# One attention layer and one expert layer in a fused kernel: diagonal probabilities summed on GpSimd, expert weights held stationary, stacks filled by two queues

## The chip, the cores and the metric

The kernel runs on one core of a Trainium2 chip (trn2). The metric is the device time of one execution, in microseconds (us). Five engines work side by side and meet at semaphores: TensorE (PE, matmuls), ScalarE (ACT), VectorE (DVE), GpSimd (POOL) and SyncE (SP, which issues transfers). ACT and POOL issue transfers too.

## What is computed

x is 2048 tokens of 128 channels. The reference, cut to what matters:

```python
# attention, 16 heads of 8 channels, relative positions
term1 = einsum('bhqd,bhkd->bhqk', Q, K)
term2 = einsum('bhqd,kd->bhqk', Q, r)                 # r: sinusoids
term3 = einsum('hd,bhkd->bhk', u, K)[:, :, None, :]
term4 = einsum('hd,kd->hk', v, r)[None, :, None, :]
scores = (term1 + term3 + _rel_shift(term2 + term4)) / sqrt(dk)
attn = softmax(scores, axis=-1)
x = _layernorm(x + einsum('bhqk,bhkd->bqhd', attn, V).reshape(B, S, -1) @ Wo + bo)
# mixture of experts, 2 of 8 per token, 512 hidden channels
topv, topi = top_k(x @ router_w.T + router_b, 2); gates = softmax(topv)
for e in range(8):                                    # a scan
    w = sum(gates * (topi == e), axis=-1)
    h = silu(x @ gate_w[e].T) * (x @ up_w[e].T)
    acc = acc + (h @ down_w[e].T) * w[..., None]
x = _layernorm(x + acc)
```

_rel_shift makes a score depend on query minus key: keys at or before the query take one row of the shifted matrix, keys two or more behind it another, and the key just behind it takes none.

## The kernel before, in words

**Prologue (0 to 100 us).** PE projects queries, keys and values in four chunks of 512 tokens (`keys`, `queries`, `swapped_queries`, `take_high`, `take_middle`, L697 to L727), ACT and DVE split queries (split[0]), turned queries (split[1]) and keys (split[2]) into three bf16 parts each. Per head these parts are stacked into four operands, q_low, k_low, q_up and k_up ("low": keys up to the query; "up": keys behind it), by transfers inside the SBUF: 6 for the keys, 12 for the first half of the queries and 12 for the other half of head 0, then 18 for head 1, all issued by SP (`stack_keys`, `stack_queries`, `stack_turned`, L641 to L658; called at L670 to L682). POOL issues the constants' transfers, 19 later ones among them (L1022). `values(c)` (L756) projects chunk c to v_nxt (channels in partitions) and v_rows (tokens in partitions), for which ACT's copies signal a_row (L926, L928); `next_scores` (L771) forms the scores of the key just behind each query, from the product nxt that POOL makes (L1026), and DVE copies them out (L992).

**First items.** The softmax needs each query's largest score, so a head's scores are formed twice. In the first pass a "max" item is a tile of 128 queries by 512 keys in one of four PSUM banks (PE, L264, L267, L270), which DVE reduces (L428, L431): 68 items a head. Then DVE's chain `dve_maximum` (L408), a "rows" item that turns the result (L299, L445), and two transfers that place it in the operands (`place_maximum`, L556, L561). FIRST_ITEMS (L77) is head 0's 68 items, its rows and LEAD = 12 items of head 1; three of the four `values`, `next_scores`, `side_weights` and six `residual` products stand between the items on PE (L807 to L813). DVE takes the items in the same order (L990).

**Heads (100 to 909 us).** `pe_head` (L382) interleaves, per head, 68 score tiles with the next heads' max items: a group g (four key blocks of 128) is 16 tiles of 128 keys by 512 queries (L338, L341; the "up" side of the diagonal block included) and a 17th with the "low" side of four diagonal blocks (L330). ACT takes the exponential of each tile into a slot of probs (L499). POOL zeroes the wrong half of each diagonal block (L523) and of the 17th tile (L528). `pe_values` (L345) multiplies a key block's four tiles with the values, 4 tiles after its last (LAG); the 17th tile needs four more products of 128 queries (L356). `act_result` (L480) copies a finished head out of pv_ps after tile 5 of the next head, and the next head's first value products wait for that (o_read). Here PE's written order sets the order of the work.

```python
            def pe_values(pe, hd, n):                    # L345
                    for c in range(NC):                  # L355, the 17th tile
                        last = nc.tensor.matmul(bank[32 * c:32 * c + 32, g * P:(g + 1) * P],
                    last = nc.tensor.matmul(bank[32 * c:32 * c + 32, :], v_head[s][:, kb, :], src,
```

**Routing (915 to 947 us).** After the layer norm, DVE finds each token's two experts (L1347 to L1358) and the gates from ACT's exponential (L1365 to L1367), then, when PE's ranking products are done (L1193), each row's slot in 39 blocks of 128 rows of one expert each (L1372 to L1396), the matrices marks (L1400; ACT makes the other half, L1269) and at_col (L1404, 32 of them), which PE multiplies (L1199). DVE turns the sum into row numbers (L1408 to L1414) and block owners (L1419 to L1424).

**Expert blocks (949 to 1087 us).** Per block b: POOL gathers 128 rows of x (`get`, L1161), PE transposes them (`turn`, L1211), ACT keeps them (L1274). PE holds the block's x stationary and streams the 512 columns of the gate weights (L1241) and the up weights (L1247), whose address in wg and wu is read from owner (`expert_of`, L1229). ACT takes silu (L1283), DVE multiplies (L1439); this hid has tokens in partitions, so PE turns it in four pieces (`finish_hidden`, L1218), ACT keeps it (L1278) and PE multiplies with the down weights (`down`, L1226). DVE copies the result (L1432), POOL scatters it (`put`, L1168).

**End (1088 to 1116 us).** SP loads each token's two rows back in four groups (L1145). Per group DVE multiplies by the gates and adds in eight instructions (L1449), then the layer norm: statistics on DVE, root and scaling on ACT (L1294, L1297), store by SP (L1150).

## Time and profile before

| | |
|---|---|
| three runs, median (lowest to highest) | 1118.02 us (1117.55 to 1119.4) |
| the profiled execution's own time | 1117.88 us |
| its span, first to last instruction | 1116.1 us |
| PE busy | 1018.1 us, 91% |
| DVE busy | 833.5 us, 75% |
| ACT busy | 679.4 us, 61% |
| POOL busy | 219.9 us, 20% |
| mean granted TensorE clock | 0.946 of 2.4 GHz |

"Busy" is the time in which an engine had an instruction under way; matmuls are pipelined and overlap, so the distance between the starts of two rows tells what one costs, not its duration. A float32 matmul is two records. The granted clock is 1.00 (2.4 GHz) or 0.50 (1.2 GHz) at a time. In a row of a timeline the first number is the start in us from the span's start, the second how long the merged instructions lasted; then engine, line, instruction, out<-in, shapes, xcount, and in brackets how long the engine had been idle and what ended that.

### The profile page before, as it was taken

What the parts mean: (1) busy time and instruction counts of PE and PEld (TensorE: products, weight loads), DVE (VectorE), ACT (ScalarE), POOL (GpSimd) and SP (SyncE); (2) the same over time, 40 slices, a digit from 0 to 9 for tenths busy, and PEclk for the clock granted to TensorE, in tenths of its full rate; (3) what the DMA queues carried; (4) which work ended last, traced back from release to release, by engine and by line L of the source; (5) the groups of instructions that cost most, each with busy time, mean ns of one, the idle gap of its engine ahead of it and who ended that gap; (6) DMA issues with size and microseconds to landing.
All of it is one profiled execution on the core that took longest, in us unless ns stands there. A gap on an engine that the chain in (4) does not pass through costs nothing. (4 is left out here: it accounts for less than half of the span.)

```text
span 1116.1 us, 19897 instructions
## 1 busy us (share of the span) xinstructions
PE 1018.1 (91%) x6818; PEld 438.6 (39%) x6818; DVE 833.5 (75%) x1593; ACT 679.4 (61%) x1325; POOL 219.9 (20%) x463
## 2 busy tenths in 40 slices
PE   6598999999999999999999999999999962999990
PEld 2253434343434334343434344333433231565650
DVE  5679888888888888888888888888884848222325
ACT  6312777777777777777677776777777743333332
POOL 7100111111111111111111111111111100455540
PEclk9776999999999999999999999999999985899995
DMA  8461020202111020202011020202110015111103
GB/s 220 50 199 45 1 54 1 54 3 53 25 30 41 15 54 2 55 2 53 15 41 38 17 55 1 54 2 53 31 39 11 4 62 205 34 39 41 39 31 115
DMA packets 23241, 52.57 MB, mean 47 GB/s; under 512 B 8460, under 2 KB 10892, under 8 KB 22248
## 3 DMA queue, kind: packets, MB, share of 16 engines
q1 hardware_dynamic: 18056, 42.35, 14.0%
q0 software_dynamic: 3936, 7.62, 2.5%
q10 hardware_dynamic: 1152, 1.35, 0.4%
q8 instruction: 56, 0.92, 0.4%
q14 instruction: 41, 0.34, 0.1%
HBM read 35.30 MB, written 12.98 MB: 43 GB/s over the span
## 5 line engine op out<-in xcount | busy, mean ns | idle before, releaser
L499 ACT ACTIVATE probs<-s_ps 128x512 f32<-128x512 f32 x1088 | 571.1, 604 | 249.7 <-PE s_ps L338 144.0
L428 DVE TENSOR_REDUCE red<-mx_ps 128x1 f32<-128x512 f32 x1024 | 634.7, 683 | 110.2 <-PE mx_ps L270 85.4
L365 PE MATMUL pv_ps<-probs,v_head 128*32 128x512 f32 x2048 | 272.8, 605 | 0.2 <-POOL probs L523 0.2
L267 PE MATMUL mx_ps<-k_up,q_up 111*128 111x512 bf16 (+3 forms) x640 | 225.9, 360 | 16.5 <-DMA q_up<-split 15.1
L338 PE MATMUL s_ps<-q_up,k_up 114*128 114x512 bf16 (+3 forms) x640 | 219.3, 349 | 1.3 <-ACT probs L499 1.3
L264 PE MATMUL mx_ps<-k_low,q_low 96*128 96x512 bf16 (+2 forms) x576 | 201.3, 351 | 3.2 <-DVE red L428 2.5
L341 PE MATMUL s_ps<-q_low,k_low 99*128 99x512 bf16 (+3 forms) x576 | 198.0, 346 | 4.1 <-ACT probs L499 2.0
L523 POOL TENSOR_SCALAR_AFFINE_SELECT probs<-probs 128x128 f32<-128x128 f32 x256 | 75.7, 296 | 613.3 <-ACT probs L499 612.1
L264 PEld LDWEIGHTS mx_ps<-k_low,q_low 96*128 96x128 bf16 x576 | 56.3, 98 | 146.9 <-DVE red L428 112.6
L267 PEld LDWEIGHTS mx_ps<-k_up,q_up 111*128 111x128 bf16 x640 | 63.1, 99 | 92.6 <-DVE red L428 48.8
L1439 DVE TENSOR_TENSOR hid<-sg,s_ps 128x512 f32<-128x512 f32 x39 | 26.8, 688 | 84.7 <-PE s_ps L1247 84.7
L338 PEld LDWEIGHTS s_ps<-q_up,k_up 114*128 114x128 bf16 x640 | 61.7, 98 | 58.1 <-ACT probs L499 10.2
L341 PEld LDWEIGHTS s_ps<-q_low,k_low 99*128 99x128 bf16 x576 | 56.3, 98 | 62.2 <-ACT probs L499 15.5
L365 PEld LDWEIGHTS pv_ps<-probs,v_head 128*32 128x32 f32 x2048 | 40.4, 108 | 93.1 <-ACT probs L499 75.2
L1283 ACT ACTIVATE sg<-s_ps 128x512 f32<-128x512 f32 x39 | 23.3, 597 | 84.8 <-PE s_ps L1241 84.8
L528 POOL TENSOR_SCALAR_AFFINE_SELECT probs<-probs 128x512 f32<-128x512 f32 x64 | 40.6, 634 | 121.5 <-ACT probs L499 121.5
L270 PE MATMUL mx_ps<-mk_up,id_b 128*128 128x128 bf16 x256 | 57.2, 224 | 0.0
L1226 PEld LDWEIGHTS mx_ps<-wd,hid_t 128*128 128x128 f32 x312 | 37.8, 191 | 31.8 <-issue 31.8
L1168 POOL DMA_INDIRECT y_rows<-y_blk,to_row x39 | 38.4, 984 | 54.1 <-DVE y_blk L1432 54.1
L1161 POOL DMA_INDIRECT x_blk<-x_rows,from_row x39 | 37.8, 969 | 49.6 <-DVE past L1419 38.0
L1226 PE MATMUL mx_ps<-wd,hid_t 128*128 x312 | 44.1, 285 | 1.3 <-ACT hid_t L1278 0.8
L431 DVE TENSOR_REDUCE red_d<-mx_ps 128x4 f32<-128x512 f32 x64 | 42.7, 691 | 0.1
(219 smaller groups left out, 730.7 us busy)
## 6 DMA issues: line engine op xcount, KB each, us to landing
o_scratch<-o_head SPq DMA_DIRECT2D x13, 256.0 KB, 3.2
wg<-gate_cols SPq DMA_DIRECT2D x1, 2048.0 KB, 8.1
wu<-up_cols SPq DMA_DIRECT2D x1, 2048.0 KB, 12.5
wd<-down_cols SPq DMA_DIRECT2D x1, 2048.0 KB, 9.3
back<-y_rows SPq DMA_DIRECT2D x4, 512.0 KB, 5.4
q_scratch<-split SPq DMA_DIRECT2D x1, 1536.0 KB, 6.7
r_scratch<-split SPq DMA_DIRECT2D x1, 1536.0 KB, 9.9
k_scratch<-split SPq DMA_DIRECT2D x1, 1536.0 KB, 13.6
```

Source lines behind the costliest of these rows:

```text
L264: last = nc.tensor.matmul(bank[:, 0:left], q_low[s][0:SCORE, t * P:(t + 1) * P], k_low[s][0:SCORE, k0:k0 + left], start=True, stop=True)
L267: last = nc.tensor.matmul(bank[:, left:BANK], q_up[s][0:UP_MAX_ROWS, t * P:(t + 1) * P], k_up[s][0:UP_MAX_ROWS, k0 + left:k0 + BANK], star ...
L270: last = nc.tensor.matmul(bank[:, left:left + P], id_b[:], mk_up[:], start=False, stop=True, skip_group_check=True)
L338: last = nc.tensor.matmul(bank[:, 0:up], k_up[s][0:UP_ROWS, kb * P:(kb + 1) * P], q_up[s][0:UP_ROWS, q0:q0 + up], start=True, stop=True)
L341: last = nc.tensor.matmul(bank[:, up:BANK], k_low[s][0:LOW_ROWS, kb * P:(kb + 1) * P], q_low[s][0:LOW_ROWS, q0 + up:q0 + BANK], start=True ...
L365: last = nc.tensor.matmul(bank[32 * c:32 * c + 32, :], v_head[s][:, kb, :], src, start=(kb == 0), stop=True, skip_group_check=True)
L428: nc.vector.reduce_max(red[:, s, j // NC, j % NC:j % NC + 1], bank, AX.X).then_inc(mx_read, 1)
L431: nc.vector.reduce_max(red_d[:, s, t0:t0 + TPC], bank.rearrange("p (t k) -> p t k", k=P), AX.X).then_inc(mx_read, 1)
L499: nc.scalar.activation(probs[:, n % PER_GROUP], score_bank(hd, n)[:], ACT.Exp, scale=SCALE).then_inc(s_read, 1)
L523: nc.gpsimd.affine_select(out=v, in_=v, compare_op=ALU.is_ge, fill=0.0, base=-2, pattern=[[-1, P]], channel_multiplier=1).then_inc(picked, 1)
L528: nc.gpsimd.affine_select(out=v, in_=v, compare_op=ALU.is_ge, fill=0.0, base=0, pattern=[[0, TPC], [1, P]], channel_multiplier=-1).then_in ...
L1226: last = nc.tensor.matmul(y_ps, hid_t[:, b % 3, f * P:(f + 1) * P], wd[:, bass.ds(base + f * C, C)], start=(f == 0), stop=(f == FB - 1))
```

## The change

Nine things are done together.

1. `pe_scores`: the diagonal "low" tile becomes the first of its group of 17; ACT writes it to a buffer of its own, low_probs. POOL zeroes its wrong half, zeroes the wrong half of the "up" side as before, and adds the two halves (a new instruction per key block). The four products of 128 queries per group are gone. probs has 16 slots for 17.
2. `pe_values` goes by key block and runs 4 tiles after the block's last; the first block of a head no longer has FIRST_LAG's two tiles more.
3. FIRST_ITEMS ends with 4 items of head 1 for 12; the 8 others move into head 0 (FIRST_LEAD).
4. The head's stacks are issued by two queues: the runs of three parts by SP, the two other runs by POOL. The 19 later constants move from POOL to SP, behind these.
5. All four `values` and `next_scores` stand ahead of the first item on PE; ACT's copies of the values stand between its query work (`keep_values`), and ACT copies the next-key scores. POOL makes nxt in four pieces.
6. Routing: POOL makes the second half of marks and at_col 24 to 31; the three gate instructions move behind the owners.
7. Expert blocks: ACT copies the block's gate weights to wg_blk, DVE its up weights to wu_blk (two buffers each); PE holds 128x128 pieces of these stationary and streams the block's x (`project`), so that hid comes out with hidden channels in partitions. `finish_hidden` and ACT's copy hid_t are gone.
8. End: POOL multiplies the first rows by their gate and adds x1, ACT multiplies the second rows, DVE adds the two.
9. Buffers: rest lies in num, id_rw in o_head, neg_b in m_parts; ACT loads the table of the exponential at the start.

Its core (lines that only rename or repeat are left out):

```diff
-FIRST_ITEMS = [("max", 0, j) for j in range(PAIRS)] + [("rows", 0, 0)] + [("max", 1, j) for j in range(LEAD)]
+FIRST_ITEMS = [("max", 0, j) for j in range(PAIRS)] + [("rows", 0, 0)] + [("max", 1, j) for j in range(FIRST_LEAD)]
...
+                pe.wait_ge(s_read, hd.h * TILES + (tile_of(kb, NC - 1) + 1 + NC))
+                pe.wait_ge(picked, hd.h * T + (kb + 1))
+                for c in range(NC):
+                    nc.tensor.matmul(pv_ps[0][32 * c:32 * c + 32, :], v_head[s][:, kb, :], probs[:, (NC * kb + c) % PSLOTS],
+                                     start=(kb == 0), stop=True, skip_group_check=True).then_inc(p_free, 1)
...
+                            nc.gpsimd.affine_select(out=v, in_=v, compare_op=ALU.is_ge, fill=0.0, base=-2,
+                                                    pattern=[[-1, P]], channel_multiplier=1).then_inc(up_picked, 1)
+                            pool.wait_ge(low_picked, group + 1)
+                            pool.wait_ge(up_picked, hd.h * T + kb + 1)
+                            nc.gpsimd.tensor_tensor(v, v, low[:, (i - 1) * P:i * P], ALU.add).then_inc(picked, 1)
...
-                stack_turned(sp, Head(0), 0, S // 2, first_half)
+                stack_turned(sp, Head(0), WIDE_RUN, 0, S // 2, first_half)
...
-                values(0)
+                for c in range(NC):
+                    values(c)
...
+                next_scores()
                 for i, item in enumerate(FIRST_ITEMS):
-                    if i in VALUES_AT:
-                        values(1 + VALUES_AT.index(i))
-                    if i == NEXT_SCORES_AT:
-                        next_scores()
...
                 high_queries(3)
+                keep_values(0)
                 middle_turned(2)
                 middle_queries(3)
+                keep_values(1)
                 high_turned(3)
+                keep_values(2)
                 middle_turned(3)
...
+                wait_keys(pool)
+                stack_keys(pool, Head(0), OTHER_RUNS, more_keys)
...
+                for r in range(VEC_ROWS, ROWS):
+                    nc.gpsimd.tensor_scalar(at_col[:, r], count_cols_sb[:], col_f[:, r:r + 1], None,
+                                            ALU.is_equal).then_inc(in_col_pool, 1)
...
+                def project(o, weights, b):
+                    for f in range(FB):
+                        last = nc.tensor.matmul(o[:, f * P:(f + 1) * P], weights[:, b % 2, f * P:(f + 1) * P],
+                                                x_blk_t[:, b % 3], start=True, stop=True)
...
+                def set_ups(b):
+                    base = dve.value_load(owner[0:1, b:b + 1], min_val=0, max_val=(NE - 1) * FF)
+                    if b >= 2:
+                        dve.wait_ge(u_full, b - 1)
+                    nc.vector.tensor_copy(wu_blk[:, b % 2], wu[:, bass.ds(base, FF)]).then_inc(wu_set, 1)
...
+                    for t in range(t0, t1):
+                        nc.gpsimd.tensor_scalar(back[:, t, 0], back[:, t, 0], gate[:, 0, t:t + 1], None,
+                                                ALU.mult).then_inc(first_by, 1)
+                    nc.gpsimd.tensor_tensor(x1[:, t0:t1], x1[:, t0:t1], back[:, t0:t1, 0],
+                                            ALU.add).then_inc(half_sum, 1)
```

How the order moves at three places of PE's program. First, the end of the prologue, ahead of head 0's first max item, before:

```order
L763 MATMUL pv_ps<-xt,w_sb 128x512 [waits k_low_set,k_middle,pads,k_whole,wv_in,k_high,filled]
L767 MATMUL s_ps<-w_sb,xt 128x128 x4
L267 MATMUL mx_ps<-k_up,q_up 128x512 [waits slot_consts,by_cos,consts,by_sin,first_keys,q_low_set,first_half,q_middle,mx_read,q_whole,q_high]
L270 MATMUL mx_ps<-mk_up,id_b 128x128
L267 MATMUL mx_ps<-k_up,q_up 128x512 [waits mx_read] x3
L763 MATMUL pv_ps<-xt,w_sb 128x512 [waits a_row]
```

and now (L778 and L782 are `values`, L791 is `next_scores`, L270 the first max item):

```order
L778 MATMUL pv_ps<-xt,w_sb 128x512 [waits k_low_set,k_middle,pads,k_whole,wv_in,k_high,filled]
L782 MATMUL s_ps<-w_sb,xt 128x128 x4
L778 MATMUL pv_ps<-xt,w_sb 128x512 [waits a_row]
L782 MATMUL s_ps<-w_sb,xt 128x128 x4
L778 MATMUL pv_ps<-xt,w_sb 128x512 [waits a_row]
L782 MATMUL s_ps<-w_sb,xt 128x128 x4
L778 MATMUL pv_ps<-xt,w_sb 128x512 [waits a_row]
L782 MATMUL s_ps<-w_sb,xt 128x128 x4
L791 MATMUL pv_ps<-of_head_sb,nxt 128x16 [waits by_cos,slot_consts,by_sin,consts,q_low_set,a_row,q_middle,g_prod,q_whole,q_high]
L791 MATMUL pv_ps<-of_head_sb,nxt 128x16 x15
L270 MATMUL mx_ps<-k_up,q_up 128x512 [waits more_half,first_half,mx_read,more_keys,first_keys]
L273 MATMUL mx_ps<-mk_up,id_b 128x128
```

Three rounds of values, each behind a wait on ACT's copies (a_row), and the next-key scores have moved from between the items to ahead of the first.

Second, the end of a group of key blocks within a head, before (L365 value products, L356 those of the 17th tile):

```order
L341 MATMUL s_ps<-q_low,k_low 128x512 [waits s_read]
L264 MATMUL mx_ps<-k_low,q_low 128x512 [waits mx_read]
L341 MATMUL s_ps<-q_low,k_low 128x512 [waits s_read]
L365 MATMUL pv_ps<-probs,v_head 32x512 [waits picked,s_read]
L365 MATMUL pv_ps<-probs,v_head 32x512 x3
L356 MATMUL pv_ps<-probs,v_head 32x128 [waits picked]
L356 MATMUL pv_ps<-probs,v_head 32x128 x3
L267 MATMUL mx_ps<-k_up,q_up 128x512 [waits mx_read]
```

and now (L363 value products):

```order
L349 MATMUL s_ps<-q_low,k_low 128x384
L270 MATMUL mx_ps<-k_up,q_up 128x512 [waits mx_read]
L349 MATMUL s_ps<-q_low,k_low 128x512 [waits s_read]
L363 MATMUL pv_ps<-probs,v_head 32x512 [waits picked,s_read]
L363 MATMUL pv_ps<-probs,v_head 32x512 x3
L267 MATMUL mx_ps<-k_low,q_low 128x512 [waits mx_read]
L349 MATMUL s_ps<-q_low,k_low 128x512 [waits s_read]
L267 MATMUL mx_ps<-k_low,q_low 128x384 [waits mx_read]
```

The block of four products of 128 queries, with its wait on POOL, is gone, and the next instruction follows the 512-query products.

Third, an expert block from the transpose of x on, before (L1218 turns hid, L1233 and L1226 are the owner's load and the down products):

```order
L1211 MATMUL mx_ps<-id_f,x_blk 128x128 [waits x_kept,x_got3]
L1218 MATMUL pv_ps<-id_f,hid 128x128 [waits t_kept,hid_done]
L1218 MATMUL pv_ps<-id_f,hid 128x128 x3
L1247 REGISTER_ALU
L1247 MATMUL s_ps<-wu,x_blk_t 128x512
L1233 TENSOR_LOAD owner
L1233 ISA x2
L1226 REGISTER_ALU [waits y_kept,t_kept]
L1226 MATMUL mx_ps<-wd,hid_t 128x128
```

and now (L1273 is `project`, L1268 `turn`, L1282 `down`):

```order
L1273 MATMUL s_ps<-x_blk_t,wg_blk 128x128 x3
L1268 MATMUL mx_ps<-id_f,x_blk 128x128 [waits x_kept,x_got3]
L1273 MATMUL s_ps<-x_blk_t,wu_blk 128x128 [waits wu_set,hid_done]
L1273 MATMUL s_ps<-x_blk_t,wu_blk 128x128 x3
L1289 TENSOR_LOAD owner
L1289 ISA x2
L1282 ISA [waits y_kept,hid_done]
L1282 MATMUL mx_ps<-wd,hid 128x128
```

The four turns of hid are gone, a product of 512 columns is four of 128 with weights of their own, and `down` waits on hid instead of on ACT's copy of the turned one.

## Rows read from the trace of the kernel before

**Rows 1.** Timeline of PE, prologue and first items (columns as told above)
```profile
40.10 0.59 PE L267 MATMUL mx_ps<-k_up,q_up 111*128 111x512 bf16 x1 [15.06 <-DMA q_up<-split]
...
45.68 1.04 PE L763 MATMUL pv_ps<-xt,w_sb 128*128 128x512 f32 x2
...
60.60 6.85 PE L776 MATMUL pv_ps<-of_head_sb,nxt 128*128 128x16 f32 x32
```
**Rows 2.** Timeline of DVE, first items
```profile
67.92 4.88 DVE L428 TENSOR_REDUCE red<-mx_ps 128x1 f32<-128x512 f32 x8 [5.38 <-PE mx_ps L264]
...
92.74 0.28 DVE L445 CAST m_rows<-mx_ps 48x128 bf16<-48x128 f32 x1 [0.40 <-PE mx_ps L299]
```
**Rows 3.** Timeline of ACT, prologue
```profile
28.50 0.68 ACT L873 ACTIVATE probs<-mx_ps,uv 128x512 f32<-128x512 f32 x1
...
47.66 0.60 ACT L928 ACTIVATE v_rows<-s_ps 128x512 f32<-128x512 f32 x1 [0.29 <-PE s_ps L767]
```
**Rows 4.** Stretch, length, PE, PEld, DVE, ACT, POOL busy, granted clock, DMA share, GB/s
```profile
60.00:65.00 5.00, 5.00 (x24) 4.75 (x23) 2.54 (x5) 0.00 (x0) 0.00 (x0) 0.50 0.49 51
```
**Rows 5.** Timeline of SP, transfers that place head 0's maxima
```profile
93.91 0.74 SPq L561 DMA_DIRECT2D q_up<-m_rows  x1
```
**Rows 6.** Timeline of PE, first score tile of head 0
```profile
99.92 0.31 PE L338 MATMUL s_ps<-q_up,k_up 114*128 114x128 bf16 x1
```
**Rows 7.** Timeline of all engines, a head's change: value products, 17th tile
```profile
303.44 1.06 PE L365 MATMUL pv_ps<-probs,v_head 128*32 128x512 f32 x8
...
304.32 0.40 PE L356 MATMUL pv_ps<-probs,v_head 128*32 128x128 f32 x8
...
304.66 0.39 PE L267 MATMUL mx_ps<-k_up,q_up 111*128 111x512 bf16 x1
...
307.48 0.10 PEld L341 LDWEIGHTS s_ps<-q_low,k_low 99*128 99x128 bf16 x1 [0.46 <-ACT probs L499]
```
**Rows 8.** The same view, last group of a head: POOL's select and value products
```profile
345.71 0.29 POOL L523 TENSOR_SCALAR_AFFINE_SELECT probs<-probs 128x128 f32<-128x128 f32 x1 [2.95 <-ACT probs L499]
...
347.55 1.07 PE L365 MATMUL pv_ps<-probs,v_head 128*32 128x512 f32 x8
...
348.55 0.39 PE L267 MATMUL mx_ps<-k_up,q_up 111*128 111x512 bf16 x1
```
**Rows 9.** Timeline of POOL, prologue
```profile
35.44 3.81 POOL L1026 TENSOR_TENSOR nxt<-probs 128x2047 f32<-128x2047 f32 x1 [8.53 <-DVE split L957]
```
**Rows 10.** Timeline of all engines, routing
```profile
930.30 0.27 PE L1193 MATMUL pv_ps<-picks,ones_b 128*128 128x128 bf16 x1
...
932.09 0.29 DVE L1372 TENSOR_REDUCE count<-pv_ps 128x8 f32<-128x128 f32 x1
...
939.16 5.29 DVE L1404 TENSOR_SCALAR at_col<-count_cols_sb,col_f 128x128 bf16<-128x128 bf16 x32
```
**Rows 11.** Timeline of all engines, one expert block
```profile
1002.58 1.02 PE L1241 MATMUL s_ps<-wg,x_blk_t 128*128 x2
...
1003.55 0.60 PE L1218 MATMUL pv_ps<-id_f,hid 128*128 128x128 f32 x4
...
1003.98 1.02 PE L1247 MATMUL s_ps<-wu,x_blk_t 128*128 x2
...
1004.64 0.97 POOL L1161 DMA_INDIRECT x_blk<-x_rows,from_row  x1 [0.30 <-issue]
1004.99 0.97 PEld L1226 LDWEIGHTS mx_ps<-wd,hid_t 128*128 128x128 f32 x8 [0.81 <-issue]
...
1005.99 1.02 PE L1241 MATMUL s_ps<-wg,x_blk_t 128*128 x2
```
**Rows 12.** Timeline of all engines, last down products and end
```profile
1085.71 1.13 PE L1226 MATMUL mx_ps<-wd,hid_t 128*128 x8 [0.76 <-ACT hid_t L1278]
...
1093.67 1.14 DVE L1449 SCALAR_TENSOR_TENSOR y<-back,gate,x 128x128 f32<-128x128 f32 x4 [6.50 <-DMA back<-y_rows]
...
1111.75 1.65 ACT L1297 ACTIVATE res<-y,shift,rstd 128x128 f32<-128x128 f32 x4 [0.44 <-DVE shift L1318]
```

More of the change, by code:

```diff
@@ L40 @@
 LEAD = 12
+FIRST_LEAD = 4
 MSLOTS = 4
@@ L43 @@
 LAG = 4
-FIRST_LAG = 2
-PSLOTS = PER_GROUP
+PSLOTS = T
+WHOLE = NC * T
 M_OPS = 7
@@ L60, in head_items @@
     if h + 1 < NH:
-        items += [("max", 1, j) for j in range(LEAD, PAIRS)]
+        items += [("max", 1, j) for j in range(LEAD if h else FIRST_LEAD, PAIRS)]
     if h + 2 < NH:
@@ L64, in head_items @@
     if h + 1 < NH:
-        items.insert(PAIRS - LEAD + (MSLOTS if h + 2 < NH else 0), ("rows", 1, 0))
+        items.insert(PAIRS - (LEAD if h else FIRST_LEAD) + (MSLOTS if h + 2 < NH else 0), ("rows", 1, 0))
     if h == NH - 1:
@@ L325, in pe_scores @@
                 bank = score_bank(hd, n)
-                if i == T:
-                    for c in range(NC):
-                        t = TPC * c + g
-                        last = nc.tensor.matmul(bank[:, c * P:(c + 1) * P], k_low[s][0:LOW_ROWS, t * P:(t + 1) * P],
+                if i == 0:
+                    for r in range(TPC):
+                        t = TPC * g + r
+                        last = nc.tensor.matmul(bank[:, r * P:(r + 1) * P], k_low[s][0:LOW_ROWS, t * P:(t + 1) * P],
                                                 q_low[s][0:LOW_ROWS, t * P:(t + 1) * P],
@@ L378, in pe_last_values @@
             def pe_last_values(pe, hd):
-                for m in range(TILES - NC - 1, TILES):
-                    pe_values(pe, hd, m)
+                for kb in range(T):
+                    if tile_of(kb, NC - 1) + LAG >= TILES:
+                        pe_values(pe, hd, kb)
             def pe_head(pe, hd, even):
@@ L1225, in down @@
                     for f in range(FB):
-                        last = nc.tensor.matmul(y_ps, hid_t[:, b % 3, f * P:(f + 1) * P],
+                        last = nc.tensor.matmul(y_ps, hid[:, b % 3, f * P:(f + 1) * P],
                                                 wd[:, bass.ds(base + f * C, C)],
@@ L1399, in _ @@
                 assert k == D_EQ
-                nc.vector.tensor_tensor(marks[:, :, 1, :], in_blk[:],
-                                        ordinals_sb[:].unsqueeze(2).to_broadcast([P, ROWS, BLOCKS]),
-                                        ALU.mult).then_inc(marked, 1)
-                for r in range(ROWS):
+                for r in range(VEC_ROWS):
                     nc.vector.tensor_scalar(at_col[:, r], count_cols_sb[:], col_f[:, r:r + 1], None,
```

332 lines of the change are left out of this document (185 added, 147 removed).

## Prediction

> **What bounds the kernel now.** I read the page's slices first, then the waits over the heads, then the timeline of each stage. In the heads (100 to 909 us) PE is packed: outside the places named below a row starts as soon as the one before has streamed its columns, and DVE and ACT wait for PE. So there a removed PE instruction is worth its start-to-start distance. The other stages are bound otherwise. In the prologue PE waits 15 us for the stacks [rows 1] and then feeds DVE, whose reductions set the pace except where PE is at other products [rows 2]. Routing is one chain on DVE. In the expert blocks PE is packed again. The end is a chain of DVE and ACT. The sum is made against the profiled execution's own time, 1117.9 us (1.8 more than its span; 0.1 under the median of the runs).
>
> **Heads.** A block of value products takes 1.00 us from its start to the next row (347.55 to 348.55) [rows 8]; with the 17th tile's four products behind it 1.22 (303.44 to 304.66) [rows 7]. The change removes 0.22 us, 64 times: 14.1. The last head is partly paced by ACT, but these four count little. Then PE stalls once in each head, 0.46 us at 307.48 for ACT [rows 7]: ACT had put the finished head's copy between two exponentials while PE asked for the next bank. The first block of values now stands one tile earlier, so that PE multiplies during that copy; 15 times about 0.33 (the stall is not as long in every head) are 5.0. What is added: POOL's sum, between ACT's exponential and the values. Its price is bounded from below by the select of the same size, 0.29, and from above by the 2047-column product, 3.81 [rows 9], of which 128 columns are 0.24 and a start. I take 0.35 and 0.1 for the wait ahead of it. The tightest case is the last group, where the select ends at 346.00 and its values start at 347.55 [rows 8]: 1.55 us of cover for 0.45, so nothing. Only at the very end, behind the last tile, does it show, with a whole block of values behind it where four small products were: +0.7. The extra work of POOL hides, as it has 80% idle; if the cover were gone, each of 256 sums would cost PE what is over. Together -18.4 (-19 to -12, the lower end if the stall stays and some sums show).
>
> **Prologue.** Halving SP's chain of stacks does not set the start of the items, as the next-key scores and all values now come ahead of them. ACT's keep_values(0) stands behind high_queries(3), which ran at 28.5 to 29.2 [rows 3]; with two copies more its signal comes at 30.0. One round of values took from 45.68 [rows 1] to 47.66 + 0.60 [rows 3], 2.6 us at the full clock; at half, where PE's part doubles, 4.2. PE has been idle before the first round, so I take 4.2, 2.6, 2.6: 39.4. The next-key scores took 6.85 us [rows 1] at a granted clock of 0.50 [rows 4] (1.2 GHz); at 2.4 GHz, 3.5. First item: 42.9, against 40.1 [rows 1]. Bounds: 41.3 with the full clock throughout, 49.5 with half.
>
> DVE needs 0.61 us an item (4.88 for 8) [rows 2]. From the first item to the end of the copy of the maxima it now takes 93.0 - 40.1 = 52.9 [rows 1, 2], of which 68 x 0.61 = 41.5 are items and 3.2 the chain, PE's first item and the copy, so 8.2 are waits for values, next-key scores and their copy. One of them, 5.38, is seen in [rows 2]. All of these go. The six residual products stay between items, and take longer at half clock than four banks cover: +2 (0 to 5). The maxima are then placed at 42.9 + 44.7 + 2 = 89.6, 3.4 earlier. Head 0 starts 6.9 us after them now (93.0 to 99.9) [rows 6], behind twelve items of head 1. With four it waits for the two placing transfers: issued until 94.65 [rows 5], and about 1.5 to land, so 3.2 after: 3.7 earlier. The 8 items cost PE 0.25 each in head 0, +2.0, and PE, after more idling, runs longer at the half clock, +1.0. Together -4.1 (-10 to +3). POOL's own stack transfers (0.55 us each, 12 of them wanted first, to some 31 us) and SP's constants end before PE asks for them.
>
> **Routing.** DVE's count starts at 932.09; without the gates it starts when the ranking products are done, 930.57 [rows 10]: -1.4. DVE then makes marks (1.46) and 32 at_col (5.29, 0.165 each) [rows 10]; now 24 at_col, 4.0, are done at 3.9 after the block matrix. POOL's half: 1248 columns at the rate of [rows 9] are 2.3, eight columns 8 x 0.29, together 4.7, against 6.7 before; PE follows a little later: -1.5, of which I keep -1.0 (-2 to +2), since POOL may be slower on these.
>
> **Expert blocks.** A block takes 3.41 us (1002.58 to 1005.99) [rows 11]: gate product and turn of x 0.97, four turns of hid 0.43 (1003.55 to 1003.98), up product 0.86 and then 0.15 of waiting for ACT's hid_t (1003.98 to 1004.99), down products 1.00 (to 1005.99). The turns and the wait go: 2.83. The gate and up products become eight records of 128 columns each, the form of the down products, which take 1.00 where 512 streamed columns take 0.86: 3.11 if they take as much. Between the two, 2.95, as the down products carry an address computed per piece (ISA rows in the order) and the new ones none. The copies: on ACT 0.6 (its keep of 512 columns [rows 3] is the nearest), on DVE between 0.3 and 0.7, each with a load of the owner ahead of it. Per block ACT then has some 2.1 and DVE 2.3 us of work, and each copy is made a block ahead (two buffers), behind DVE's result copy: hidden. POOL needs 2 x (0.97 + 0.30) = 2.54 [rows 11]. So 38 x 0.46: -17.5 (-10 to -23). The last block no longer turns hid and waits for its copy (0.76 of idle) [rows 12]: -1.3.
>
> **End.** From the first rows' landing, 1093.67, to the last scaling's end, 1113.40, are 19.7 us [rows 12], 4.5 per group on DVE. DVE now has 0.7 + 2.2 per group, ACT 4 x 0.41 for the second rows, the root, and 1.65 for the scaling [rows 12], 3.9 with its waits: ACT is next in line. Written out for four groups: 17.4. -2.3 (-4 to 0). POOL's 2.3 per group hide.
>
> **Sum:** -18.4 - 4.1 - 1.4 - 1.0 - 17.5 - 1.3 - 2.3 = -46.0: **1072 us**.
>
> **Where the Trainium skill speaks against it.** The trace shows eight loads of 128 weight columns and their products in 0.97 us [rows 11], 0.12 for each pair, hardly more than the product alone (0.107, a quarter of the turns' 0.43). "TensorE: Matmul & The Clock Gate", section "The mechanism", says by contrast that a weight load overlaps a running matmul only when it goes to other rows of the array; by that rule the new form would pay each load. Second, rows of POOL and DVE side by side: no DVE instruction in the blocks before reads and writes SBUF alone, so the trace cannot show a clash. The skill's "SBUF — State Buffer", section "SBUF: two separate sides", says that a float32 copy within SBUF on VectorE locks GpSimd out while it runs, its building of transfer descriptors included; both give a rival.
>
> **Rivals.**
> (a) The loads become the bound: slower than before. If each of the 16 new records per block paid a load of 0.12 (the 0.97 for eight [rows 11]), a block would cost 1.9 more: 39 x 1.9 = 75, so 1147. It decides the sign from 46/(39 x 16) = 0.074 us a record. The down products speak against it, as they have this very form. 3%.
> (b) Another engine bounds the blocks: POOL's two transfers plus DVE's copy of up to 0.7 shut out of its port, 2.54 + 0.7 = 3.24, or ACT and DVE late with owner loads that I have as short. 3.2 a block: +9.5, 1082. For it: no row prices the owner's load on ACT or DVE. 17%.
> (c) The chain of values and next-key scores runs at the half clock: first item at 49.5: 1079. For it: PE's granted clock there is 0.50, and each round is short. 18%.
> (d) The 17th tile's saving turns into waits for POOL's sum, or the stall stays: 12 lost: 1084. Against it: 1.55 us of cover. 6%.
> (e) Blocks at 2.83, the full clock in the prologue: 1072 - 4.6 - 1.6 - 2: 1064. 13%.
> (f) The change doesn't do what it says, one part being without effect, such as POOL's share of at_col coming last: +3. It lies in the forecast's range. The forecast itself, within 4 us: 43%.
>
> **Range.** (c) and (e) lie inside 1061 to 1086, and most of (b); outside are (a), two of (b) and (c) together, and half of (d): under 2 in 10. A measurement of this kernel can tell about 0.2% from no change, 2.2 us. All cases but (a) are faster by more: faster 0.96, within 0.2% 0.01, slower 0.03.
>
> **What would show it.** Value block to next row 1.00 everywhere and no PE row of 128-query values; no 0.46 stall at a head's first block; POOL's sum ending over 0.5 us ahead of PE's values. First max item near 43 us, next-key scores 3.5 or 6.9 us long, first score of head 0 near 93. Gate products' starts 2.95 apart, with PE and not POOL without idle time; POOL's transfers 0.97 long still. DVE's statistics of the last layer norm waiting for ACT's second rows. The forecast is wrong if the blocks stand at 3.2 or more, if the first item comes after 47, or if PE shows waits for POOL in the heads.

## The result, and the profile after

The changed kernel takes 1086.66 us (median of 4 runs, 1085.98 to 1087.62) against 1117.94 of the kernel before on the same chip: a ratio of 0.972, with a 95% interval of 0.970 to 0.974. The forecast was 1072, its range 1061 to 1086. It is 31 us faster where 46 were forecast, and the time lies just above the range. The profiled execution took 1085.98 us, 1.8 more than its span.

The page's parts 1 and 5 (engines; then groups with count, busy time, mean ns, idle time ahead):

```profile
span 1084.2 us, 20291 instructions
...
PE 986.6 (91%) x6602; PEld 456.0 (42%) x6618; DVE 850.0 (78%) x1594; ACT 686.3 (63%) x1342; POOL 367.6 (34%) x764
...
L363 PE MATMUL pv_ps<-probs,v_head 128*32 128x512 f32 x2048 | 273.6, 606 | 2.1 <-POOL probs L537 1.5
...
L537 POOL TENSOR_TENSOR probs<-probs,low_probs 128x128 f32<-128x128 f32 x256 | 117.5, 459 | 39.8 <-POOL probs L533 39.8
```

POOL's sum took 0.46 us where 0.35 was forecast. By this list PE's value products waited for it for 1.5 us in all, 1.24 of them ahead of the very last block. A further 0.11 us in each head shows only in the distances between rows (below); otherwise the sum hides, as forecast.

The prologue is where the forecast broke. Timeline of PE, DVE, POOL, ACT and SP (start, length, engine, line, operation; in brackets the idle time before and its releaser):

```profile
26.46 1.92 DVE L994 TENSOR_TENSOR probs<-probs 128x512 f32<-128x512 f32 x1
26.66 1.16 POOL L1038 TENSOR_TENSOR nxt<-probs 128x512 f32<-128x512 f32 x1
28.41 0.63 ACT L898 ACTIVATE split<-probs 128x512 bf16<-128x512 f32 x1 [2.71 <-DVE probs L994]
...
41.29 3.72 PE L791 MATMUL pv_ps<-of_head_sb,nxt 128*128 128x16 f32 x32 [0.88 <-ACT v_rows L910]
44.86 0.38 PE L270 MATMUL mx_ps<-k_up,q_up 111*128 111x512 bf16 x1
...
45.33 26.40 DVE L424 TENSOR_REDUCE red<-mx_ps 128x1 f32<-128x512 f32 x44 [3.50 <-PE mx_ps L273]
...
63.90 1.91 SPq L697 DMA_DIRECT2D bo<-bo_col  x1
...
74.77 0.43 SPq L697 DMA_DIRECT2D row_col_sb<-row_col  x1
...
76.90 0.59 PE L798 MATMUL s_ps<-o_head,o_t 128*128 128x8 f32 x2 [6.90 <-DMA row_col_sb<-row_col]
...
78.83 0.69 DVE L424 TENSOR_REDUCE red<-mx_ps 128x1 f32<-128x512 f32 x1 [7.10 <-PE mx_ps L267]
...
99.31 0.28 DVE L441 CAST m_rows<-mx_ps 48x128 bf16<-48x128 f32 x1 [0.33 <-PE mx_ps L307]
...
102.56 0.61 PE L338 MATMUL s_ps<-q_low,k_low 99*128 99x128 bf16 x4 [0.91 <-DMA q_up<-m_rows]
```

The first three rows belong to the account below. From the first item DVE works 44 items without a gap, as forecast. Then PE stands before the side weights (L798) until the last of the 19 later constants has landed: SP issued them from 63.90 to 75.20, behind the stacks of head 1, and DVE is idle for 7.10 us. The residual products behind it leave five more gaps of DVE, 3.5 us in all (1.09, 1.20, 0.73, 0.22, 0.22). The copy of the maxima ends at 99.6; before it ended at 93.0 [rows 2], and 89.6 was forecast.

By stages, in us, with boundaries read from the timelines of both profiles (head 0's first score at 99.92 and 102.56, head 1's at 150.04 and 155.76, the last head's output products at 911.18 and 903.54, the first transposition of a block at 949.36 and 941.15, the last down products at 1085.71 and 1052.97, the span's end):

| stage | before | after | difference | forecast |
|---|---|---|---|---|
| to head 0's first score | 99.92 | 102.56 | +2.6 | -7.1 |
| head 0 beyond a steady head | -0.5 | 3.5 | +4.0 | +3.0 |
| heads otherwise | 811.8 | 797.4 | -14.3 | -18.4 |
| routing | 38.18 | 37.61 | -0.6 | -2.4 |
| expert blocks | 136.35 | 111.82 | -24.5 | -18.8 |
| end | 30.39 | 31.23 | +0.8 | -2.3 |

All stages but the blocks gave less than forecast, the prologue most of all (10.7 us off in its two lines); the blocks gave 5.7 more. In the blocks, timeline of PE and PEld, one block:

```profile
976.92 0.97 PEld L1273 LDWEIGHTS s_ps<-x_blk_t,wg_blk 128*128 128x128 f32 x8
977.03 1.06 PE L1273 MATMUL s_ps<-x_blk_t,wg_blk 128*128 128x128 f32 x8
...
977.93 0.27 PE L1268 MATMUL mx_ps<-id_f,x_blk 128*128 128x128 f32 x1
978.04 1.06 PE L1273 MATMUL s_ps<-x_blk_t,wu_blk 128*128 128x128 f32 x8
978.93 1.06 PE L1282 MATMUL mx_ps<-wd,hid 128*128 x8
979.82 1.06 PE L1273 MATMUL s_ps<-x_blk_t,wg_blk 128*128 128x128 f32 x8
```

Gate products start 2.79 apart (977.03 to 979.82). Each set of eight takes 0.89, the down products too, where they took 0.97 before (from 1005.02, behind the load at 1004.99 of [rows 11], to 1005.99).

Steady heads take 49.64 us (304.67 less 155.76, by three) against 50.59. First the stall before, two rows of PE 0.51 apart where 0.22 is usual:

```profile
306.98 0.38 PE L267 MATMUL mx_ps<-k_up,q_up 111*128 111x512 bf16 x1
307.49 0.39 PE L341 MATMUL s_ps<-q_low,k_low 99*128 99x512 bf16 x1
```

So it cost 0.29 us; the 0.46 of [rows 7] is the idle time of the weight loads. It is gone. Now the changed kernel, timeline of PE, PEld and POOL:

```profile
339.71 1.07 PE L363 MATMUL pv_ps<-probs,v_head 128*32 128x512 f32 x8
340.71 0.10 PEld L256 LDWEIGHTS mx_ps<-mk_low,id_b 128*128 128x128 bf16 x1 [0.84 <-DVE red L424]
340.94 0.39 PE L259 MATMUL mx_ps<-k_low,q_low 96*128 96x128 bf16 x4 [0.16 <-DVE red L424]
...
346.38 0.45 POOL L537 TENSOR_TENSOR probs<-probs,low_probs 128x128 f32<-128x128 f32 x1 [0.15 <-POOL probs L533]
...
346.66 0.28 PE L349 MATMUL s_ps<-q_low,k_low 99*128 99x256 bf16 x1
346.98 1.06 PE L363 MATMUL pv_ps<-probs,v_head 128*32 128x512 f32 x8
```

The block at 346.98 starts 0.32 after a score of 256 columns where 0.21 was usual (344.48 to 344.69 in the kernel before), as POOL's sum ends at 346.83: 0.11 in each head. The turn of the maxima (L307, at 346.37) now stands behind a score and not behind a block of values, and starts 0.31 after it (346.06) instead of 0.22: 0.09. The row at 340.94 looks like a wait of 0.16 for DVE, which the trace lists in 14 heads, but it is none: the weight load at 340.71 belongs to a product whose record is missing. In combo2 (experiment 10) the record is there, 1.00 behind the block, as everywhere:

```profile
332.40 1.07 PE L363 MATMUL pv_ps<-probs,v_head 128*32 128x512 f32 x8
333.40 0.39 PE L256 MATMUL mx_ps<-mk_low,id_b 128*128 128x512 bf16 x1
```

Four small blocks of 0.22 and the stall of 0.29 less, 0.11 and 0.09 more: 0.97, against the 0.95 measured.

Routing and end, timelines of DVE, POOL and ACT:

```profile
928.80 2.27 POOL L1208 TENSOR_TENSOR marks<-in_blk,ordinals_sb 128x1248 bf16<-128x1248 bf16 x1 [28.72 <-DVE in_blk L1463]
...
931.05 5.19 POOL L1212 TENSOR_SCALAR at_col<-count_cols_sb,col_f 128x128 bf16<-128x128 bf16 x8
...
928.76 6.38 DVE L1468 TENSOR_SCALAR at_col<-count_cols_sb,col_f 128x128 bf16<-128x128 bf16 x24
...
1064.13 1.26 POOL L1232 TENSOR_TENSOR x<-x,back 128x512 f32<-128x512 f32 x1
1065.38 2.53 POOL L1229 TENSOR_SCALAR back<-back,gate 128x128 f32<-128x128 f32 x4
1065.50 0.78 DVE L1530 TENSOR_TENSOR y<-x,back 128x512 f32<-128x512 f32 x1 [11.05 <-POOL x L1232]
...
1067.99 1.26 POOL L1232 TENSOR_TENSOR x<-x,back 128x512 f32<-128x512 f32 x1
...
1068.42 0.85 DVE L1389 SCALAR_TENSOR_TENSOR shift<-mean_var,rstd 128x4 f32<-128x4 f32 x1
...
1069.38 0.76 DVE L1530 TENSOR_TENSOR y<-x,back 128x512 f32<-128x512 f32 x1
```

POOL's eight columns took 0.65 each, not 0.29. DVE's 24 took 6.38, not 4.0. At the end a group takes 3.88 on DVE (1065.50 to 1069.38), as POOL's four scalings and its addition take 3.86 (1064.13 to 1067.99). The shift of four columns took 0.16 before; beside POOL's addition it takes 0.85 and ends at 1069.27, when the addition ends (1069.25).

### The profile page after: what moved, and what is told of

It is laid out like the page before. It is cut to its first block and busy times, and to the rows that moved or that the text cites. A ratio compares the mean times of both kernels' runs of the same rounds, so it can differ in the third digit from the quotient of the medians.

```text
span 1084.2 us, 20291 instructions
## 1 busy us (share of the span) xinstructions
PE 986.6 (91%) x6602; PEld 456.0 (42%) x6618; DVE 850.0 (78%) x1594; ACT 686.3 (63%) x1342; POOL 367.6 (34%) x764
## 5 line engine op out<-in xcount | busy, mean ns | idle before, releaser
L500 ACT ACTIVATE probs<-s_ps 128x512 f32<-128x512 f32 x1024 | 535.5, 605 | 161.9 <-PE s_ps L346 96.0
L363 PE MATMUL pv_ps<-probs,v_head 128*32 128x512 f32 x2048 | 273.6, 606 | 2.1 <-POOL probs L537 1.5
L270 PE MATMUL mx_ps<-k_up,q_up 111*128 111x512 bf16 (+3 forms) x640 | 229.3, 363 | 0.0
L267 PE MATMUL mx_ps<-k_low,q_low 96*128 96x512 bf16 (+2 forms) x576 | 203.7, 354 | 1.8 <-DVE red L424 1.6
L537 POOL TENSOR_TENSOR probs<-probs,low_probs 128x128 f32<-128x128 f32 x256 | 117.5, 459 | 39.8 <-POOL probs L533 39.8
L270 PEld LDWEIGHTS mx_ps<-k_up,q_up 111*128 111x128 bf16 x640 | 63.0, 99 | 157.6 <-DVE red L424 118.7
L526 POOL TENSOR_SCALAR_AFFINE_SELECT low_probs<-low_probs 128x512 f32<-128x512 f32 x64 | 40.7, 636 | 139.5 <-ACT low_probs L500 139.4
L500 ACT ACTIVATE low_probs<-s_ps 128x512 f32<-128x512 f32 x64 | 38.2, 597 | 75.3 <-PE s_ps L338 75.3
L363 PEld LDWEIGHTS pv_ps<-probs,v_head 128*32 128x32 f32 x2048 | 40.8, 108 | 76.9 <-ACT probs L500 63.4
L1273 PE MATMUL s_ps<-x_blk_t,wg_blk 128*128 128x128 f32 x312 | 42.7, 282 | 0.5 <-ACT x_blk_t L1329 0.5
```

Source lines behind the costliest of these rows:

```text
L267: last = nc.tensor.matmul(bank[:, 0:left], q_low[s][0:SCORE, t * P:(t + 1) * P], k_low[s][0:SCORE, k0:k0 + left], start=True, stop=True)
L270: last = nc.tensor.matmul(bank[:, left:BANK], q_up[s][0:UP_MAX_ROWS, t * P:(t + 1) * P], k_up[s][0:UP_MAX_ROWS, k0 + left:k0 + BANK], star ...
L363: nc.tensor.matmul(pv_ps[0][32 * c:32 * c + 32, :], v_head[s][:, kb, :], probs[:, (NC * kb + c) % PSLOTS], start=(kb == 0), stop=True, ski ...
L500: nc.scalar.activation(low_probs[:, group % 2] if i == 0 else probs[:, m % PSLOTS], score_bank(hd, n)[:], ACT.Exp, scale=SCALE).then_inc(s ...
L537: nc.gpsimd.tensor_tensor(v, v, low[:, (i - 1) * P:i * P], ALU.add).then_inc(picked, 1)
L1273: last = nc.tensor.matmul(o[:, f * P:(f + 1) * P], weights[:, b % 2, f * P:(f + 1) * P], x_blk_t[:, b % 3], start=True, stop=True)
```

## The experiments

Five kernels are built on the changed one, three on the first of these, one on the kernel before, and the last joins what held. Ratios are against the kernel before on the same chip. Times differ a little from chip to chip (the kernel before: 1117.94 to 1119.68).

**1. The constants issued early (p_consts).**

```diff
     ... SP: x and the cosine table
+    the 19 transfers of later constants
     sp.wait_ge(filled, 9)
     ... stacks of head 0, stacks of head 1
-    the 19 transfers of later constants
```

> The changed kernel with the 19 later constants issued by SP ahead of its first wait (at about 5 us) instead of behind the stacks of head 1. Theory A: the 7.1 us in which DVE had no item are nothing but the wait for the last of these constants. The gap goes, the copy of the first maxima comes at 91.5 to 92.5 instead of 99.3, and the kernel takes 1086.7 - 7.5 = 1079. Theory B: the gap moves: the residual products at half clock and ACT's copies of them stay a hindrance, or the early transfers delay x and the tables; the maxima come at 95 or later and the gain is under 4 us: 1083 or more.

Measured: 1078.89 us, ratio 0.964 (0.963 to 0.966), so 7.8 less than the changed kernel. SP's and DVE's rows:

```profile
14.47 0.44 SPq L682 DMA_DIRECT2D row_col_sb<-row_col  x1
...
47.78 26.99 DVE L424 TENSOR_REDUCE red<-mx_ps 128x1 f32<-128x512 f32 x45 [5.86 <-PE mx_ps L273]
75.79 0.69 DVE L424 TENSOR_REDUCE red<-mx_ps 128x1 f32<-128x512 f32 x1 [1.02 <-PE mx_ps L267]
...
93.45 0.28 DVE L441 CAST m_rows<-mx_ps 48x128 bf16<-48x128 f32 x1 [0.33 <-PE mx_ps L307]
```

From DVE's first item to the maxima's copy are 45.7 us instead of 54.0. Theory A holds in the time (1079 forecast) and in the gap. The maxima came 1 us later than it said (93.45), as in this execution the first item itself came at 47.05 (from 40 to 50 us the granted clock was 0.63, against 0.79 in the profile of the change). Of the ten profiles of the change and its variants, eight have the first item at 43.9 to 44.9, with a granted clock of 0.76 to 0.83 from 40 to 50 us, and two (this one and p_spread) at 47 to 47.5, with 0.63 and 0.67. The code up to there is the same in all, or differs only in where SP issues the constants, and some with the early constants are among the eight: so the clock there differs from execution to execution, and with it the first item by 3 us.

**2. The heads' form alone, on the kernel before (h_only2).** The heads' functions are those of the changed kernel; prologue, routing, blocks and end are the old ones.

> The kernel before with nothing but the heads' new form (diagonal sums on GpSimd, value blocks of four tiles, the diagonal tile first). Theory A: the four small products are worth 0.88 us a head as forecast, and of the 0.33 a head for the stall nearly nothing comes, because two new short waits take its place (about 0.16 for DVE's reduction of a diagonal bank, 0.11 for POOL's sum). Then a head takes 49.6 to 49.7 us against 50.59, and the kernel 1117.9 - 14 = 1104. Theory B: the heads' form gives the 1.21 us a head that was forecast, and what is missing in the changed kernel comes from other parts (four items ahead instead of twelve, the other order of items). Then a head takes 49.4 and the kernel 1099.5.

Measured: 1105.14 us (1101.45 to 1106.61), ratio 0.988 (0.987 to 0.990), 14.5 less than the 1119.68 of the kernel before. In its trace a steady head takes 49.64 and the way from head 0's first score (99.92, as before) to the last head's output products (896.50) 796.6 instead of 811.3: 14.7. Theory A holds in its numbers. Of the two waits that it names, POOL's 0.11 is there; DVE's is not (this trace has the missing record, again 1.00 behind its block), and the 0.09 of the maxima's turn stands in its place. The heads' form gives in the kernel before what it gives in the changed one, so what is missing there is neither in the prologue nor in the four items ahead.

**3. Every block of values one tile later (h_lag5),** on p_consts: `LAG = 5` for `LAG = 4`.

> The changed kernel with the constants issued early (1078.9 in a run before) and every block of values one tile later. Theory A: PE waits 0.11 us in each head for POOL's sum of the third group's first tile, and one tile (0.22 to 0.44 us of PE's work) more hides it; the other new wait, 0.2 us for DVE's diagonal reduction, stays. A head takes 49.53 instead of 49.64, and the kernel 1.6 less: 1077.3. Theory B: the later block collides with something else (the copy of the finished head's result by ACT, which stands at a fixed tile, or a slot of probs that comes free later): a stall of 0.3 us or more comes back, a head takes 49.8 or more, 1081.5.

Measured: 1079.98 us, ratio 0.967 (0.965 to 0.969). Theory B, though with less than the 0.3 that it names: in the trace a head takes 49.78 (307.57 less 158.22, by three), 0.14 more. Timeline of DVE and PE at the turn of the maxima:

```profile
387.09 0.37 DVE L415 TENSOR_TENSOR m_parts<-m_rest,m_parts 128x16 bf16<-128x16 f32 x1
...
387.76 0.38 PE L346 MATMUL s_ps<-q_up,k_up 114*128 114x512 bf16 x1
...
388.21 0.22 PE L307 MATMUL mx_ps<-id_b,m_parts 128*48 128x128 bf16 x1
```

The wait for POOL's sum is gone, but the turn starts 0.45 after the score ahead of it where it was 0.31, and the max item behind it 0.24 after a score of 256 columns (388.47 to 388.71) that needs 0.11: 0.27 more against 0.11 less. DVE's last instruction of the maxima took 0.37 instead of 0.18, in 13 of the 16 heads; POOL's sum, which had run since 386.97, ended 0.03 before it. That DVE, held up there, frees the banks later fits with both waits; no run tests it.

**4. Twelve items of head 1 ahead of head 0 (p_lead12),** on p_consts: `FIRST_LEAD = 12`.

> The changed kernel with the constants issued early (1078.9 in a run before), with twelve items of head 1 ahead of head 0 as in the kernel before, instead of four. Theory A (the forecast's): the first score comes 3.6 us later (6.9 after the maxima's copy instead of 3.3), and head 0 is 3 us shorter (eight items less at 0.25, and less time at the half clock): +0.6, 1079.5, within 1. Theory B: head 0's extra 3.5 us are not the eight items, but PE's slow start that stays with twelve: +3 or more, 1082.

Measured: 1078.77 us, ratio 0.966 (0.963 to 0.969), no difference from p_consts that this can tell. The trace has both halves: from the maxima's copy to the first score 7.0 us (91.72 to 98.72) instead of 3.3, and from there to the end of the heads 797.5 instead of 800.6. So +3.7 and -3.1: theory A. The four items ahead are worth next to nothing, as the forecast's +2.0, +1.0 and -3.7 already said.

**5. The residual products behind every second item (p_spread),** on p_consts.

```diff
-    if SIDE_AT < i <= SIDE_AT + 6:
-        residual(3 * (i - SIDE_AT - 1))
+    if SIDE_AT < i <= SIDE_AT + 12 and (i - SIDE_AT) % 2:
+        residual(3 * ((i - SIDE_AT - 1) // 2))
```

> The changed kernel with the constants issued early (1078.9 in a run before), and the six residual products behind every second item instead of every item. Theory A: behind every item PE needs 1.7 us at the half clock and 0.92 at the full one where DVE needs 0.6, and four banks of items ahead do not cover it (3.4 us of DVE's idle time in six steps and the side weights); with two items to each, 1.2 us of DVE's work stand against 1.14 of PE's at the full clock: DVE's idle time between the first and the last item falls to 1.5 or less, -2: 1077. Theory B: PE stays at the half clock there, so that each step still takes 2.3 against 1.2, and the same idle time is only spread: no change, 1078.9, or up to 2 us more.

Measured: 1077.73 us (1075.62 to 1080.53), ratio 0.964 (0.961 to 0.966), which is p_consts within the spread. DVE's idle times between its items are 1.02, 1.14 and 0.43, 2.6 in all. Theory A's 1.5 or less did not come. In the four profiles with the early constants and the old placing these gaps are 2.6 (p_consts), 3.5, 3.7 and 3.8 us, so that a gain of up to a microsecond is neither shown nor excluded. The granted clock was 0.52 here from 70 to 80 us, against 0.66 in p_consts; one profile each doesn't separate it from the placing.

**6. All columns of ranks on DVE (r_dve):** `VEC_ROWS = 32`, with POOL making only the marks.

> The changed kernel with all 32 columns of ranks (at_col) made by DVE, and only the marks left to POOL. Theory A: DVE and POOL slow each other when both make them (0.27 us each on DVE instead of 0.165, 0.65 on POOL instead of 0.29). With POOL at the marks alone (2.3 us) DVE's 32 take 2.3 us for the first nine and 3.8 for the others, and the last is done 1.6 us earlier: 1085. Theory B: the slowness is DVE's own in the new place, and 32 take 8.5 us: 1 us slower, 1087.7.

Measured: 1086.31 us, ratio 0.972 (0.970 to 0.973), no change. DVE and POOL:

```profile
927.02 2.37 DVE L1468 TENSOR_SCALAR at_col<-count_cols_sb,col_f 128x128 bf16<-128x128 bf16 x1
...
927.02 7.40 DVE L1468 TENSOR_SCALAR at_col<-count_cols_sb,col_f 128x128 bf16<-128x128 bf16 x32
...
927.06 2.27 POOL L1208 TENSOR_TENSOR marks<-in_blk,ordinals_sb 128x1248 bf16<-128x1248 bf16 x1 [28.71 <-DVE in_blk L1463]
```

The first row is the first of the 32 by itself. Neither theory: 7.40 is neither 6.1 nor 8.5. The first column took 2.37 us and ended 0.06 after POOL's instruction (929.33); the other 31 followed at the 0.16 that each took alone [rows 10]. The same holds in the changed kernel, where the first column took 2.37 beside POOL's 2.27 and the other 23 ended 4.0 later, at 0.17 each. So DVE stands still while POOL multiplies two tensors, and is hardly slowed by POOL's columns behind it; these set the end there (2.27 + 5.19 = 7.46), as each takes POOL 0.65.

**7. At the end POOL only scales (e_scale).**

```diff
-    POOL: x1 = x1 + back0          (per group)
-    DVE:  y = x1 + back1
+    DVE:  x1 = x1 + back1
+    DVE:  y = x1 + back0           (after POOL's four scalings)
```

> The changed kernel, but at the end POOL only scales the first rows (four scalings, 2.54 us a group) and DVE does both additions. Theory A: POOL's four scalings and its addition, 3.86 us a group, set the pace at the end, and the first group waits for both. Then the first group's sum is ready 1.4 us earlier and a group takes 3.75 on DVE (2.2 for the norm as before, two additions of 0.76): -1.7, 1085.0. Theory B: what costs is that POOL and DVE hold each other back (DVE's shift took 0.66 to 0.85 us beside POOL against 0.16 alone), so that DVE with two additions beside POOL's scalings takes 4.3 or more a group: no gain, 1086.7 or above.

Measured: 1084.81 us, ratio 0.970 (0.969 to 0.972); from the last down products to the span's end 29.7 us instead of 31.2. Theory A. DVE and POOL:

```profile
1066.15 0.18 DVE L1386 SCALAR_TENSOR_TENSOR shift<-mean_var,rstd 128x4 f32<-128x4 f32 x1
1066.36 0.75 DVE L1526 TENSOR_TENSOR x<-x,back 128x512 f32<-128x512 f32 x1
...
1060.46 10.22 POOL L1229 TENSOR_SCALAR back<-back,gate 128x128 f32<-128x128 f32 x16 [5.62 <-DMA back<-y_rows]
```

POOL's 16 scalings run without a break beside all this, and DVE's shift takes 0.18 again and its addition 0.75, against 0.69 when POOL is idle (a small instruction, std at L1383, took 0.30 for 0.17). What held DVE for whole instructions was POOL's addition, with its two tensor inputs.

**8. Two more copies on DVE in each block (f_extra),** whose result nobody uses.

> The changed kernel with two more copies of 512 float32 columns from memory to memory of the chip's SBUF on DVE in each expert block (their result is used by nobody). Theory A: PE alone bounds a block, DVE has over 1 us to spare and POOL's building of its two transfers goes on beside the copies: a block stays at 2.79 us and a transfer at 0.98, and the time at 1087. Theory B: such a copy shuts POOL out of its port while it runs, so that POOL's 2.57 us a block grow by up to 3 x 0.43 to 3.9 and POOL bounds the blocks: 39 x 1.1 more, 1127 or above.

Measured, in a single execution: 1086.42 us; a block stays at 2.79. Groups from 950 to 1045 us:

```profile
L1205 POOL DMA_INDIRECT y_rows<-y_blk,to_row x35 | 36.7, 1048 | 21.1 <-DVE y_blk L1505 21.1
L1198 POOL DMA_INDIRECT x_blk<-x_rows,from_row x34 | 33.1, 973 | 10.4 <-issue 10.4
...
L1516 DVE COPY spare<-wu 128x512 f32<-128x512 f32 x68 | 26.0, 424 | 0.0
```

Theory A. POOL's transfers took 1.05 and 0.97 us instead of 0.99 and 0.97: 0.06 longer in one of the two, where 1.27 us of copies ran in each 2.79. That one, the scatter, stood beside the three copies from 0.17 us after its start to its end, block after block; the gather stood beside none. From issue to landing they took 2.3 and 2.6 us (medians), against 2.3 and 2.5.

**9. Without the copies of weights (f_fixed).** Every block takes expert 0's gate and up weights from where they were loaded, so experts 1 to 7 are not computed with their own.

> The changed kernel without the two copies of weights in each expert block: gate and up products of every block take expert 0's weights straight from where they were loaded (so the computed output is another). Theory A: the copies cost nothing, and 2.79 us is the pace of PE's 24 products and one transposition: a block stays at 2.79, 1086.5. Theory B: the copies or their signals hold PE up in each block, or POOL's two transfers (0.985 + 0.30 each, 2.57 a block) would come next: then a block takes 2.57 to 2.7, 1078 to 1083.

Measured, in a single execution: 1085.37 us, a block at 2.79 (976.39 to 979.18). Theory A: the two copies are hidden entirely, and 2.79 is PE's own pace.

**10. The parts put right together (combo2):** constants early, POOL only scaling at the end, marks and columns on DVE again.

> The changed kernel with the three parts put right that the runs before showed: the 19 later constants issued early by SP, POOL only scaling at the end, and all of at_col and of the marks on DVE again, as in the kernel before, so that POOL is idle in routing. Theory A (each cost is local, and POOL and DVE do not work at the same time in routing: 32 columns took DVE 7.40 us beside POOL's 2.27 of marks, that is 5.1 and the whole of POOL's time): -7.8 for the constants, -1.5 at the end, and routing 1.46 + 5.29 = 6.7 instead of 7.5, -0.8: 1086.7 - 10.1 = 1076.6. Theory B (the two side by side did no harm in routing and the 7.40 was DVE's own): marks on DVE add 1.5 instead: 1078.9.

Measured: 1077.42 us, ratio 0.963 (0.962 to 0.964), against 0.972 for the change: faster than both kernels, and 0.8 from theory A's 1076.6. In routing DVE's columns are back at their old price:

```profile
921.45 1.46 DVE L1460 TENSOR_TENSOR marks<-in_blk,ordinals_sb 128x1248 bf16<-128x1248 bf16 x1
922.83 5.28 DVE L1464 TENSOR_SCALAR at_col<-count_cols_sb,col_f 128x128 bf16<-128x128 bf16 x32
```

1.46 + 5.28 alone are 0.7 us shorter than the two engines side by side.

## Why the prediction was wrong in size, and where it held

**The step that failed** is the last sentence on the prologue: POOL's stack transfers "and SP's constants end before PE asks for them". I had priced POOL's issues (0.55 each, and they took that), but not SP's queue: 19 constants were moved behind 16 stack transfers, whose single issues took up to 5.4 us (24.71 to 30.11; 48.30 to 53.21). PE asked at 70.0 and went on at 76.9, when the last had landed. Experiment 1 gives the 7.8 us back. The trace before would not have warned me either: there SP issued all 48 stack transfers from 21.49 to 70.25, none over 1.96 us, so that the eight which SP issues from 39.67 on and then the constants (11.3 us of issues, 1.7 to land) would have been through by 68.4, by an estimate from these rows. With two queues SP's 16 alone lasted until 63.86. Why an issue takes longer now stays open; it is so in experiments 1 and 10 too (up to 5.7 and 5.5), so it isn't the constants. What the two queues are worth by themselves no run shows either.

The first item was 2 us late (44.86 for 42.9). 1.2 of these are a term that I had put at nothing: DVE's addition at 26.46 took 1.92 us instead of 0.69 beside POOL's new product (26.66 to 27.82), ACT waited for it until 28.41, and so its copies of the first round ended at 31.2 instead of 30.0. Then the rounds took 4.5, 2.7 and 2.9 for 4.2, 2.6 and 2.6, while the next-key scores took the 3.6 of the full clock, not the 6.9 of rival (c). The residual products took 3.5 for 2, head 0's extra 4.0 for 3. The range of the prologue, -10 to +3, held no case for a transfer that is late, only for a slow clock. The misses outside the blocks are 20 us together; that the sum is off by only 15 is owed to the blocks' 5.7, which is luck.

**Heads, -14.3 for -18.4.** The term of 14.1 for the small products was right (four blocks a head, 0.22 less each: 0.88 of the 0.95 a head). The term of 5.0 for the stall was not. It was taken from the idle time of the weight loads; by the distance of PE's rows the stall was worth 0.29 a head. It went, but the new order put a block behind POOL's sum (0.11) and the turn of the maxima behind a score (0.09), so that 0.09 a head are left, some 1.4 us in all. "1.55 us of cover" was read from the last group, in the old order; the block that waits is another, and its select ended at 346.22, 0.65 ahead of the 346.87 at which it could have started, where the wait ahead of the sum, the sum and the way to PE take 0.76 (0.15, 0.46, 0.15). Experiment 2 shows the same 49.64 without any other part of the change. Experiment 3 shows that shifting all blocks moves the waits and doesn't remove them.

**Expert blocks, -24.5 for -18.8.** The direction was right and rival (a) did not come: a load and its product of 128 columns took 0.11 us together. I took 2.95 as the middle between 2.83 and 3.11, where 3.11 came from the down products' 1.00. But this price held the wait ahead of them: the load had only started at 1004.99 [rows 11], behind ACT, and could not run beside the product before. Without the wait a set of eight takes 0.89, the down products too, though they still carry the computed address in which I had looked for the difference. That the loads run beside products on the same rows (PEld from 976.92 to 977.89 beside the eight products from 977.03) speaks against the rule of the Trainium skill on which rival (a) stood ("TensorE: Matmul & The Clock Gate", "The mechanism"), read as other rows alone. The same section also names a background weight buffer, and the trace fits with this. Rival (b) did not come either: experiments 8 and 9 show that DVE and ACT have room, and that copies on DVE hardly touch POOL's transfers.

**Routing, -0.6 for -2.4, and end, +0.8 for -2.3.** The gates' 1.4 came (PE's last ranking product to DVE's count: 0.4 instead of 1.8). The rest was lost to POOL, twice: its price per column was put at 0.29, for which the forecast names no row and which was 0.65, and its work was assumed to go on beside DVE's. I had looked for a clash of the two in the expert blocks alone, where it did not come, and not in the prologue, in routing and at the end, where it did; a bound for it (the two durations added) should have stood in the sum. Of the end I wrote that "POOL's 2.3 per group hide": POOL has 3.86 per group and sets the pace.

## What to carry to other kernels

When transfers change queues, write down the whole queue in order with the price of each issue, including what stands ahead, and compare the landing of the last with the moment at which it is asked for; as the price itself can change with the queues, it needs a wide bound, and independent constants belong ahead of the first wait of a queue, not behind its work. Price a stall by the distance between PE's rows, not by the idle time of its weight loads. A wait that is removed is only worth what the next wait in the same order leaves of it: go through all later buffers of the moved block before counting it. Before sharing work between DVE and GpSimd, add the durations of GpSimd's instructions with two tensor inputs to DVE's; if the sum isn't shorter than DVE alone, leave it on DVE.

## What the runs showed of the hardware

- DVE stands still for the whole of a GpSimd instruction with two tensor inputs, if its own works in SBUF: one column took 2.37 us beside POOL's 2.27 and ended 0.06 after it (experiment 6), and a shift of four columns ended 0.02 us after POOL's addition. Beside GpSimd's scaling with one tensor input it did not (0.75 for 0.69, experiment 7), nor did its reductions from the score banks (0.69 in the heads beside 256 sums). "SBUF — State Buffer", section "SBUF: two separate sides", in the Trainium skill describes this as an exclusive lock, and the trace agrees in the prologue too, where a DVE addition took 3.89 us (from 32.40) beside three products of POOL that took 3.25 (from 32.48). The part of the rule that the forecast used, a float32 copy shutting out GpSimd's transfers, is not borne out: with three copies of 0.42 us each beside it the scatter took 0.06 us more (experiment 8).
- SP's issues of stacks took 0.7 us (36.98, 37.72 us) and up to 5.4 (24.71), while POOL issued stacks too; with SP alone, in the kernel before, 0.6 to 2.0. That an issue waits for transfers under way would explain this; no run here tests it.
- Weight loads of 128 float32 columns run fully beside the products of the set before, once nothing waits ahead of them: 0.11 us for a load and its product.
